# A two-layer gated cross-attention kernel: weight turns two steps later in the last expert chunk, more PSUM banks around attention, and batch 1's expert rows added on GpSimd

### What does this kernel compute?

```python
x = x + tanh(g_xattn[0]) * L0_xattn(layernorm(x), ctx, ctx, mask, ...)
x = x + tanh(g_ffn[0])   * L0_ffn(layernorm(x), Wr, W1, W2)      # 8 experts, top 2
x = x + tanh(g_xattn[1]) * L1_xattn(layernorm(x), ctx, ctx, ...)
x = x + tanh(g_ffn[1])   * L1_ffn(layernorm(x), ...)             # gate, up, down; rounded

# L0_ffn: the 4096 rows (token, choice), sorted by expert, are cut into 8 chunks of 512
h   = gelu(einsum('ecd,edf->ecf', chunks, W1))
eo  = einsum('ecf,efd->ecd', h, W2).reshape(S, D)
out = zeros((N, D)).at[rev].add(eo * sw[:, None])
```

### What was edited?

1. In the last expert chunk ScalarE copies turned tile `f - 2` at step `f`, and the seventh after the chunk. TensorE's program there is as before.
2. Side products get banks of their own: at the end of attention 7, 0, 1, 2 and 3, at its beginning 6 and 7 in turn. Each waits for the last one in its own bank only. Two of layer 1's eight value products stand in the end of attention of layer 0, and no longer four; they use banks 4 to 7.
3. GpSimd does `combine(1)`. ScalarE's queue gathers the rows of batch 0 alone; SyncE's queue gathers those of batches 1 to 3 once batch 0's are there. VectorE waits for GpSimd and takes the statistics alone.

```diff
-VALUES_IN_END = [("on", NB - 1, 3), ("Ta", NB - 1, 0), ("Ta", NB - 1, 1), ("O", NB - 1, 0)]
+VALUES_IN_END = [("on", NB - 1, 3), ("Ta", NB - 1, 1)]
...
+def misc_bank(name):
+
+    if name in END:
+        return {"on": 7, "Ta": name[2], "O0": 2 + name[2], "O": 2 + name[2]}[name[0]]
+    return 6 if name[2] == 1 and name[0] in ("Tx", "Q") and name[1] == 0 else 7
+
+
+def last_in_bank(L, name):
+
+    earlier = [n for n in MISC_LIST[:MISCS[L, name] - 1] if misc_bank(n[1]) == misc_bank(name)]
+    return earlier[-1] if earlier else None
...
@@ SyncE, attention @@
+                if L:
+                    sp.wait_ge(s("taken0"), 32)
+                    for b in range(1, NB):
+                        for k in range(2):
+                            sp.dma_start(gbuf[b][:, k, :, :], eo_v[b, k]).then_inc(s(f"taken{b}"), 16)
                 keep(L, 0, 0)
...
@@ GpSimd, attention @@
                 if L == 0:
                     late_contexts()
+                else:
+                    combine(1)
...
@@ TensorE @@
-                ins = nc.tensor.matmul(ps[:, n % 4, j * D:(j + 1) * D], ...
+                ins = nc.tensor.matmul(ps[:, 4 + n % 4, j * D:(j + 1) * D], ...
...
-                    i = MISCS[L, name]
-                    if i > 1:
-                        last = MISC_LIST[i - 2]
+                    last = last_in_bank(L, name)
+                    if last:
...
-                    out = ps[:, MISC, :]
+                    out = ps[:, misc_bank(name), :]
...
@@ ScalarE, expert chunk @@
-                    if last and f < len(TURNS):
-                        turn_weights(f)
+                    if last and f >= 2:
+                        turn_weights(f - 2)
...
             take(NE, 0, NE // 2)
+            turn_weights(len(TURNS) - 1)
             for i in range(2):
                 act.wait_ge(s(f"eo_put{i}"), 64 * NE // 2)
-            for b in range(NB):
-                for k in range(2):
-                    act.dma_start(gbuf[b][:, k, :, :], eo_v[b, k]).then_inc(s(f"taken{b}"), 16)
+            for k in range(2):
+                act.dma_start(gbuf[0][:, k, :, :], eo_v[0, k]).then_inc(s("taken0"), 16)
...
@@ VectorE, attention @@
                     if L and name == ("Q", 0, 1):
+                        dve.wait_ge(s("p_cmb"), 4)
                         for i in range(TB, 2 * TB):
-                            combine(i)
+                            tile_stats(i)
                         variance(TB, 2 * TB)
                         inverse_root_alone(TB, 2 * TB)
```

More of the change, by code:

```diff
@@ L650, in combine @@
                     g.wait_ge(s(f"taken{b}"), 32)
-                    rows, done = x_res[:, TB * b:TB * (b + 1), :], 4 * (b - 2)
+                    rows, done = x_res[:, TB * b:TB * (b + 1), :], 4 * (b - 1)
                     share = cT_b.rearrange("p k n -> p (k n)").rearrange("p (t d) -> p t d", d=D)
@@ L754, in later_value @@
                     for k in range(KD):
-                        ins = nc.tensor.matmul(ps[:, n % 4, j * D:(j + 1) * D], cT_four[b][:, k, tile * P:(tile + 1) * P], wvT[1][:, k, :],
+                        ins = nc.tensor.matmul(ps[:, 4 + n % 4, j * D:(j + 1) * D], cT_four[b][:, k, tile * P:(tile + 1) * P], wvT[1][:, k, :],
                                                start=k == 0, stop=k == KD - 1)
@@ L763, in later_key @@
                     pe.wait_ge(s("d_kv"), n - 1)
+                else:
+                    pe.wait_ge(s("a_v1"), 7 + n)
                 for k in range(KD):
@@ L848, in context @@
                         pe.wait_ge(s("a_vc"), LATE_VALUES[name] - 1)
+                    elif b >= 2:
+                        pe.wait_ge(s("d_misc"), DVE_MISCS[0, ("Q", 0, 1)])
                     if kind == "vc" and b == 1:
@@ L950, in _ @@
                         pe.wait_ge(s("a_mt"), 2 * (gp - 2) + k + 1)
-                    else:
-                        pe.wait_ge(s("a_v1"), 6 + 2 * gp)
                     pe.wait_ge(s("d_xna"), TB * (gp + 1))
@@ L1141, in later_value @@
                     act.wait_ge(s(f"v1_put{b % 2}"), 16)
-                nc.scalar.copy(v_two[b % 2][:, 2 * half:2 * half + 2, :, 0:DH], ps[:, n % 4, :].rearrange("p (t h c) -> p t h c", t=2, c=DH)).then_inc(s("a_v1"), 1)
+                nc.scalar.copy(v_two[b % 2][:, 2 * half:2 * half + 2, :, 0:DH], ps[:, 4 + n % 4, :].rearrange("p (t h c) -> p t h c", t=2, c=DH)).then_inc(s("a_v1"), 1)
             def later_key(n):
@@ L1428, in low @@
                     dve.wait_ge(s("a_qk"), HIGHS[L, name])
-                    v.scalar_tensor_tensor(out=qk[:, m, 1, :].bitcast(F32R), in0=ps[:, MISC, :], scalar=bq[L][:, m:m + 1], in1=qk[:, m, 0, :],
+                    v.scalar_tensor_tensor(out=qk[:, m, 1, :].bitcast(F32R), in0=ps[:, misc_bank(name), :], scalar=bq[L][:, m:m + 1], in1=qk[:, m, 0, :],
                                            op0=ALU.add, op1=ALU.subtract).then_inc(s("d_misc"), 1)
@@ L1478, in residual @@
                     rows = x_res[:, b * TB + 2 * i:b * TB + 2 * i + 2, :].rearrange("p t d -> p (t d)")
-                    v.scalar_tensor_tensor(out=rows, in0=ps[:, MISC, :], scalar=gates[:, L:L + 1], in1=rows,
+                    v.scalar_tensor_tensor(out=rows, in0=ps[:, misc_bank(name), :], scalar=gates[:, L:L + 1], in1=rows,
                                            op0=ALU.mult, op1=ALU.add).then_inc(s("d_misc"), 1)
@@ L1558, in attention @@
                             for i in (2 * TB + 2 * h - 2, 2 * TB + 2 * h - 1):
-                                dve.wait_ge(s("p_cmb"), 4 * (i // TB - 1))
+                                dve.wait_ge(s("p_cmb"), 4 * (i // TB))
                                 tile_stats(i)
```

### Where does the old version spend its time?

The page is one execution under the profiler, slowest core; times in us unless marked ns, Lnnn a source line. Parts: engine busy times, 40 slices in busy tenths (PEclk is TensorE's granted clock), DMA queues, the critical chain, the costliest instruction groups (busy, mean ns, idle before and its releaser), DMA issues.

```text
span 977.9 us, 11802 instructions
## 1 busy us (share of the span) xinstructions
PE 783.1 (80%) x4186; PEld 418.9 (43%) x4186; DVE 632.1 (65%) x1027; ACT 520.3 (53%) x736; POOL 181.9 (19%) x153
## 2 busy tenths in 40 slices
PE   6798989999989628999999661369889999983655
PEld 3333333433347416788888440123233333322324
DVE  6576788888705477655555203497788788815684
ACT  2145677677763405676677320116567776771543
POOL 1162020000010047533311101090220000000204
PEclk9878899999999859999999975659799999996787
DMA  8863433353038754333330226412144343000002
GB/s 279 251 246 88 111 94 107 86 143 99 2 133 333 283 158 129 129 130 130 129 107 22 108 47 191 132 25 65 43 90 142 99 141 90 11 1 0 1 0 87
DMA packets 57097, 109.06 MB, mean 112 GB/s; under 512 B 7962, under 2 KB 30234, under 8 KB 55507
## 3 DMA queue, kind: packets, MB, share of 16 engines
q1 hardware_dynamic: 48386, 94.98, 31.6%
q0 software_dynamic: 3072, 8.39, 2.7%
q10 hardware_dynamic: 5584, 4.98, 1.6%
HBM read 67.95 MB, written 39.86 MB: 110 GB/s over the span
## 4 chain that ended last, share of the span: by engine, by line
PE 62%; DVE 19%; ACT 7%; DMA 4%; issue 3%; POOL 2%; SPq 1%; POOLq 0%; ACTq 0%; DVEq 0%
PE ps L897 11%; PE ps L881 9%; PE ps L998 7%; PE ps L1009 6%; PE ps L870 6%; DVE arena L1455 5%; PE ps L806 3%; PE ps L816 3%; PE ps L1010 3%; ACT arena L1210 3%; PE ps L829 2%; PE ps L824 1%; PE ps L765 1%; DVE k_stack L1695 1%; DVE stats L1381 1%
## 5 line engine op out<-in xcount | busy, mean ns | idle before, releaser
L1455 DVE TENSOR_REDUCE arena<-ps 128x2 f32<-128x1024 f32 x256 | 310.2, 1222 | 84.3 <-PE ps L870 80.2
L1210 ACT ACTIVATE arena<-ps 128x1024 f32<-128x1024 f32 x256 | 259.8, 1023 | 97.8 <-PE ps L881 97.3
L897 PE MATMUL ps<-arena 128*32 128x512 f32 x1024 | 142.4, 629 | 6.8 <-ACT arena L1210 6.3
L881 PE MATMUL ps<-q_stack,k_stack 51*128 51x512 f32 x512 | 130.2, 509 | 7.1 <-DVE arena L1455 6.7
L870 PE MATMUL ps<-k_stack,q_stack 49*128 49x512 f32 x512 | 115.5, 453 | 25.2 <-DVE arena L1455 7.7
L1009 PE MATMUL ps<-q_stack,k_stack 128*128 128x512 f32 x256 | 97.9, 415 | 25.9 <-DVE k_stack L1695 23.7
L1695 DVE TENSOR_TENSOR k_stack<-arena,k_stack 128x512 fp32r<-128x512 f32 x64 | 48.2, 753 | 102.4 <-ACT k_stack L1279 102.4
L881 PEld LDWEIGHTS ps<-q_stack,k_stack 51*128 51x128 f32 x512 | 49.0, 189 | 144.2 <-issue 118.2
L998 PE MATMUL ps<-k_stack,q_stack 128*128 128x512 f32 x384 | 102.7, 405 | 2.4 <-DVE k_stack L1678 2.4
L998 PEld LDWEIGHTS ps<-k_stack,q_stack 128*128 128x128 f32 x384 | 70.3, 195 | 17.6 <-DVE k_stack L1678 2.8
L870 PEld LDWEIGHTS ps<-k_stack,q_stack 49*128 49x128 f32 x512 | 52.0, 201 | 51.3 <-issue 19.1
(11 more groups left out here) (218 smaller groups left out, 999.8 us busy)
## 6 DMA issues: line engine op xcount, KB each, us to landing
arena<-L_ffn_W SPq DMA_DIRECT2D x16, 1024.0 KB, 8.4
q_stack<-q_parts SPq DMA_DIRECT2D x64, 192.0 KB
k_stack<-k_parts SPq DMA_DIRECT2D x64, 192.0 KB
q_parts<-arena SPq DMA_DIRECT2D x16, 512.0 KB, 2.8
values<-arena SPq DMA_DIRECT2D x6, 1024.0 KB, 5.5
arena<-values SPq DMA_DIRECT2D x6, 1024.0 KB, 6.5
arena<-ctxT SPq DMA_DIRECT2D x8, 512.0 KB, 5.2
k_parts<-arena SPq DMA_DIRECT2D x8, 512.0 KB, 5.3
```

The lines of the kernel that those rows point to most:

```text
L881: ins = nc.tensor.matmul(ps[:, bank(L, name) + i, :], ks[rows, u, pr, k * P:(k + 1) * P], qs[rows, u, pr, :], start=True, stop=True)
L897: ins = nc.tensor.matmul(ps[GW * j:GW * (j + 1), PV, :], v_augs[b % 2][:, k, HU * u + j, :], pt[:, k, j, :], start=k == 0, stop=k == TB - 1)
L1210: nc.scalar.activation(pt[:, k, pr:HU:HP, :], ps[:, bank(L, name):bank(L, name) + 2, :], ACT.Exp, scale=DH ** -0.5).then_inc(s("a_pair"), 1)
L1455: v.tensor_reduce(nmax[:, pr:HU:HP, qt], ps[:, bank(L, name):bank(L, name) + 2, :], axis=AX.X, op=ALU.max, negate=True).then_inc(s("d_pair ...
```

### How long did it take before?

| | before |
|---|---|
| median of 3 runs | 984.16 us (981.25 to 984.89) |
| the profiled execution | 979.63 us, its span 977.9 us |
| TensorE busy | 783.1 us (80%) |
| VectorE busy | 632.1 us (65%) |
| ScalarE busy | 520.3 us (53%) |
| GpSimd busy | 181.9 us (19%) |
| mean granted TensorE clock, as a share of full speed | 0.897 |

### Did it help?

The kernel now needs 3.1% less time.

The changed kernel took 950.58 us in the median (947.65 to 958.83), beside 982.70 us for the kernel before: a ratio of 0.969, with a 95% interval from 0.962 to 0.977. A second set of runs gave 953.34 against 982.73 us, 0.971 (0.966 to 0.975). It is faster, and the 955 us of the forecast lie within 5 us of both. One execution further down, of the changed kernel with GpSimd's sums held, counts as slow (958.20 us, 1.6% above the fastest of its kernel) and is left out of the medians and ranges.

What follows compares the result with a forecast made beforehand. The prediction took the last expert chunk, in lockstep between ScalarE and TensorE, as the largest term. Savings of 23 + 4.5 + 1.5 = 29 us led to 955 us, expected between 949 and 963.

Steps and rivals of the forecast that it cites:

- The chunk is in lockstep, and TensorE will set its pace: 27 us instead of 50.4: Last expert chunk: with copies two steps later, 24 us of TensorE work plus 3 of waits, saving 23 us.
- the last chunk had less to do than the seventh: Expert chunks: the last takes 50.40 us against the seventh's 23.54, though it was said to have less to do.
- Layer 1's attention begins 4 to 5 us earlier, since VectorE no longer adds batch 1's rows, and GpSimd has time enough: Layer 1's attention beginning: maxima 4 to 5 us earlier, also from unshared projection banks; GpSimd has 15 us or more.
- sums that end too late: Slower case: late gather or slow GpSimd makes VectorE wait, and lockstep stays; about 990 us, chance 0.01 for slower.
- the larger half: Layer 1's attention beginning: additions claimed as the larger half of VectorE's 8.5 us adding and normalising batch 1.
- The end of layer 1's attention gives 1 to 2 us: Layer 1's attention end: second output product no longer waits 0.94 us and turned tiles overlap, 1 to 2 us saved.
- The end of layer 0's attention gives nought to 1 us: Layer 0's attention end: counted as nought to 1 us, since TensorE has the same products to do.
- The sum: Whole kernel: savings of 23 + 4.5 + 1.5 = 29 us, to 955 us.

### Why the forecast held in its sum and missed in some of its terms

The main cause of the result is the last expert chunk, which ScalarE's copies of the turned weights no longer hold up. With the later copies as the only change, it took 26.06 us instead of 50.40, and the kernel 957.01 us instead of 981.85.

- *The chunk is in lockstep, and TensorE will set its pace: 27 us instead of 50.4.* Right. It takes 26.06 us, of which TensorE is busy for 23.73; forecast a saving of 23 us, measured 24.3. ScalarE used to wait 4.21 us for a tile that TensorE made in the same step, and TensorE then waited 2.71 us for the work behind ScalarE; both waits are gone. About 6 of the 24.3 us are clock: TensorE's busy time on the same 138 matrix instructions fell from 29.86 to 23.73 us, and the granted clock rose from 0.83 of full speed (2.4 GHz) to 1.00. The waits came first: before, two products with W2 began 6.20 us apart while the clock was still 1.00, and the clock fell later in the chunk. That the last chunk had less to do than the seventh is not so for TensorE, which at full clock was busy for 23.73 us in it against 23.43.

- *Layer 1's attention begins 4 to 5 us earlier, since VectorE no longer adds batch 1's rows, and GpSimd has time enough.* This step failed. The first maxima came 32.55 us after batch 0's rows, not 30.08: 2.5 us later. GpSimd did have the time: in the changed kernel its sums end at 589.42 and VectorE needs them at 600.24. But the sums run beside VectorE's work on batch 0, which is on the path to the first projection, and hold up its operations there: a product of 128x4 elements with itself took 1.92 us instead of 0.16, and the first turned row came 15.84 us after batch 0's rows (574.96 to 590.80) instead of 9.12. The forecast looked only for sums that end too late. The additions taken from VectorE were also a little less than half of the 8.5 us, eight operations of 0.47 to 0.48 us, and not the larger half. The size of the miss depends on the clock: in the kernel with the later copies alone, whose second projection of the queries ran at half clock, this stretch took 31.87 us. Putting the sums behind VectorE's work on batch 0, with nothing else altered, gave 25.90 and 25.75 us to the first maxima, 4.2 to 4.3 us below the kernel before; in one set of runs beside the changed kernel itself, that kernel took 946.08 us against 953.34, in another the two could not be told apart (949.28 and 950.58). So the saving that was forecast exists in its stretch, once the sums start later.

  On the mechanism the Trainium skill, page "SBUF — State Buffer", section "Who interferes with whom", states that VectorE and GpSimd share a pair of ports, that a VectorE instruction with two SBUF inputs contends with a GpSimd instruction that reads SBUF, and that whoever comes first keeps the pair for the whole instruction. The trace agrees: the product with two SBUF inputs waited for GpSimd's addition to end, while a reciprocal with one input took 0.18 us in the middle of that same addition, and another product with two inputs, which began at 585.08, 0.02 us before GpSimd's next instruction, took 0.16 us. The other three operations that were held up have one tensor input beside scalars, so the rule of two inputs does not cover them; the same section counts `tensor_scalar`, which they are, among the operations that can enter a mode with both ports and then contend. No run here shows which mode they ran in.

- *The end of layer 1's attention gives 1 to 2 us.* Right in kind, too small. From the last weighted sum to the normalised rows, the profile of the kernel before took 17.75 us, and the five profiles with banks of their own 12.8 to 13.1. Only about half of this is the banks. With the later copies alone, so still with one bank, the stage took 15.50 us at nearly full clock (0.99), 2.4 to 2.7 us more than with banks of their own; the other 2.25 us lie between two profiles with one bank, at 0.79 and 0.99. Both output products took 3.75 and 1.97 us before, the first at half clock, and 1.96 us each with the later copies alone; in the changed kernel they take 3.72 us together. What the banks give is the wait of 0.94 us between the output products and the overlap of the turns, the first of which no longer waits 0.90 us for the last head group. With banks of their own the clock was 0.97 or more in this stage in all five profiles; with one bank it was 0.71, 0.79 and 0.99, so that the banks keep it up is likely but not shown. The stage before, with the later copies alone, and in the changed kernel (stretch and length; busy time and count of PE, PEld, DVE, ACT and POOL; clock; DMA share; GB/s):

```profile
877.39:893.38 15.99, 9.15 (x36) 5.68 (x36) 4.88 (x11) 3.04 (x4) 0.00 (x0) 0.79 0.00 1
```

```profile
851.13:864.88 13.75, 6.90 (x36) 4.29 (x36) 4.88 (x11) 3.04 (x4) 0.00 (x0) 0.99 0.00 1
```

```profile
849.38:860.43 11.05, 6.54 (x36) 4.39 (x36) 4.88 (x11) 3.04 (x4) 0.00 (x0) 0.97 0.00 0
```

- *The end of layer 0's attention gives nought to 1 us.* Right in its size: from the last weighted sum to the normalised rows it took 19.30 us in both profiles. The reason given, that TensorE has the same products to do, is only part of it. VectorE gets the last residual 3.5 us sooner in that stage, but then waits 4.92 us instead of 1.47 for the square roots. These stand in ScalarE's program behind six copies of value products; four of the six products now come after the output products, where two did before, and one of the copies waits for a store. Before and after (timeline):

```profile
304.11 0.25 DVE L1400 RECIPROCAL rstd<-std 128x16 f32<-128x16 f32 x1 [1.47 <-ACT std L1132]
```

```profile
294.56 0.58 ACT L1163 COPY arena<-ps 128x512 f32<-128x512 f32 x1 [1.69 <-DMA values<-arena]
...
297.89 0.25 DVE L1421 RECIPROCAL rstd<-std 128x16 f32<-128x16 f32 x1 [4.92 <-ACT std L1153]
```

- *The sum.* Forecast 29 us, measured 32.1 and 29.4 in two sets of runs. The stages that the change reaches give about 26 in the first profile: 24.3 for the chunk and 4.6 for the end, less 2.5 for the beginning and 0.6 before it. So it is partly luck that the sum came so close: the beginning fell short of its forecast by 7 us, and 1.3 us more from the chunk, 3 from the end and 6.2 from a stretch for which nothing had been forecast made up for it. The rest of the profile's 32.3 us is mostly the first 305 us, which were 6.2 us shorter. That is not shown to be the change: the same stretch took 299.0 to 309.0 us in the five profiles with the new banks and 300.8 to 305.2 in the three without, and between 60 and 105 us of the kernel before the clock was 0.73 of full speed, against 0.92 in the changed kernel's same work, which took 45.0 and 40.6 us. What gives the other 3 to 6 us of the medians stays open; so does why GpSimd's part alone cost 7.4 us in the median, with 4.3 in its stretch.

### What carries over to other kernels?

A program that takes, in its own step, what another engine makes late in the same step ties the two engines together if that engine's next step hangs on what comes behind. Here taking it two steps later removed the wait, and the two banks that were there were room enough for the tiles in between. Work given to GpSimd is not free for VectorE just because it ends in time: look at what VectorE does meanwhile, and put the sums behind the small operations of the chain that others wait for. Judge a stage by its own stretch over several profiles before giving a difference to the change.

### What did the runs show of the hardware?

VectorE operations on 128x4 elements, 0.16 to 0.17 us by themselves, took 1.66 to 1.92 us in the changed kernel beside GpSimd operations of 1.89 to 2.35 us, and one on 128x256 took 2.31 us instead of 0.41: what was left of GpSimd's instruction set the cost, and not the work of VectorE's. In the three profiles in which the sums overlap this work, the first turned row came 15.5 to 15.8 us after batch 0's rows, in the five others 9.1. The clock went with the waits: in the last chunk it was 0.81 to 0.83 in the three profiles with 2.3 to 3.0 us of idle time ahead of every step's products but the first's, and 1.00 in the five without.
